# Slot one-hots a tile ahead, reordered first loads and centrings, and four expert walks with four weight buffers in a transformer block

**Profiler page.** The page is one execution under the profiler, slowest core; times in us unless marked ns, Lnnn a source line. Parts: engine busy times, 40 slices in busy tenths (PEclk is TensorE's granted clock), DMA queues, the critical chain, the costliest instruction groups (busy, mean ns, idle before and its releaser), DMA issues.

```text
span 2526.5 us, 33205 instructions; the slowest of 8 cores (2487.4 to 2526.5 us)
## 1 busy us (share of the span) xinstructions
PE 2276.0 (90%) x11317; PEld 1065.8 (42%) x11543; DVE 1057.9 (42%) x1789; ACT 841.7 (33%) x1361; POOL 573.4 (23%) x540
## 2 busy tenths in 40 slices
PE   2899998677889997959799998999999999999998
PEld 1355544333334443424344444444444444444443
DVE  1767779555478871212122222204233140423314
ACT  1243433222378872313233332332221313222130
POOL 2003332222444412213122222202111020211102
PEclk8899999899899998979899999999999999999999
DMA  8385654222439649697746546743223141322312
GB/s 197 87 174 129 138 129 89 62 63 49 72 72 159 134 134 173 153 109 143 172 118 159 128 115 139 149 119 117 67 84 108 45 140 42 117 67 84 109 59 84
DMA packets 188149, 283.41 MB, mean 112 GB/s; under 512 B 88080, under 2 KB 113040, under 8 KB 184784
## 3 DMA queue, kind: packets, MB, share of 16 engines
q0 software_dynamic: 58496, 116.97, 26.6%
q1 hardware_dynamic: 129488, 164.31, 21.8%
HBM read 467.84 MB, written 71.04 MB: 213 GB/s over the span
## 4 chain that ended last, share of the span: by engine, by line
PE 75%; DMA 9%; DVE 6%; issue 3%; SPq 2%; POOL 2%; ACT 1%; DVEq 0%; POOLq 0%; ACTq 0%
PE pb L894 18%; PE pb L912 17%; PE pb L564 13%; DMA wrb<-wr,widx 7%; PE pb L792 6%; PE pb L841 5%; PE pb L748 4%; PE pb L806 4%; PE pb L704 4%; PE pb L860 2%; DVE bst L968 1%; POOL ohl L1770 1%; PE pb L829 1%; DVE kp L993 1%; DVE fk L1002 1%
## 5 line engine op out<-in xcount | busy, mean ns | idle before, releaser
L894 PE MATMUL pb<-h2t,fc 128*128 128x512 bf16 x2008 | 443.8, 381 | 6.1 <-DVE h2t L1414 3.8
L912 PE MATMUL pb<-fc,ge 128*128 128x512 bf16 x2006 | 441.0, 379 | 2.2
L894 PEld LDWEIGHTS pb<-h2t,fc 128*128 128x128 bf16 x2048 | 201.0, 98 | 247.7 <-issue 7.9
L912 PEld LDWEIGHTS pb<-fc,ge 128*128 128x128 bf16 x2048 | 200.4, 98 | 241.6
L1691 ACT ACTIVATE ge<-pb,f1c 128x512 bf16<-128x512 f32 x256 | 175.9, 687 | 295.6 <-PE pb L894 295.6
L564 PE MATMUL pb<-wk,xt 128*128 128x512 bf16 x993 | 248.6, 402 | 25.9 <-DVE wk L957 22.8
L564 PE MATMUL pb<-wv,xt 128*128 128x512 bf16 x998 | 231.8, 381 | 4.0 <-DVE wv L957 2.3
L841 PE MATMUL pb<-wrb,xgt 128*128 128x512 bf16 x612 | 162.0, 405 | 76.2 <-DMA wrb<-wr,widx 75.2
L1434 DVE SCALAR_TENSOR_TENSOR th<-th,acc 128x1024 f32<-128x1024 f32 x32 | 39.1, 1223 | 381.3 <-ACT th L1702 381.3
L1911 POOL TENSOR_TENSOR tt<-tt,y1d 128x1024 f32<-128x1024 f32 x32 | 67.8, 2118 | 525.5 <-DVE tt L1440 525.5
L1858 POOL DMA_INDIRECT wrb<-wr,widx x79 | 78.4, 992 | 476.5 <-PE pb L829 475.9
(11 more groups left out here) (191 smaller groups left out, 2837.1 us busy)
## 6 DMA issues: line engine op xcount, KB each, us to landing
xb<-x SPq DMA_DIRECT2D x64, 512.0 KB, 4.4
xt<-xT POOLq DMA_DIRECT2D x24, 1024.0 KB, 13.1
yr_d<-yr SPq DMA_DIRECT2D x79, 256.0 KB, 2.2
xo<-x SPq DMA_DIRECT2D x32, 512.0 KB, 3.5
out<-xo SPq DMA_DIRECT2D x32, 512.0 KB, 2.6
xn_d<-xn SPq DMA_DIRECT2D x32, 256.0 KB, 2.6
y_d<-y SPq DMA_DIRECT2D x32, 256.0 KB, 4.2
h_d<-h SPq DMA_DIRECT2D x32, 256.0 KB, 3.3
```

The lines of the kernel that those rows point to most:

```text
L894: last = t.matmul(pb[m % 4][:, :], fc1.ap()[:, c * HID + o * 128:c * HID + o * 128 + 128], h2t.ap()[:, c * 512:(c + 1) * 512], start=c == ...
L912: last = t.matmul(pb[4 + 2 * (i % 2) + h][:, :], ge.ap()[:, k * 512 + q * 128:k * 512 + q * 128 + 128], fc2.ap()[:, k * D + h * 512:k * D ...
```

**Timings so far.**

| | us |
|---|---|
| median of 3 runs (lowest, highest) | 2582.69 (2524.02, 2710.48) |
| the profiled execution, its own time | 2528.1 |
| its span on the slowest core (core 6) | 2526.5 |
| spans of the 8 cores | 2487.4, 2503.3, 2495.5, 2507.7, 2496.3, 2503.8, 2526.5, 2493.6 |
| TensorE busy | 2276.0 (90%) |
| VectorE, ScalarE, GpSimd busy | 1057.9, 841.7, 573.4 |
| granted TensorE clock, mean of core 6 | 0.963 |

**Computes.**

```python
xn = layernorm(x)
# s: attention and MLP
q, k, v = split(layernorm(xn) @ qkv_w.T);  q = elu(q) + 1;  k = elu(k) + 1
kv = einsum('bhnd,bhne->bhde', k, v);      ksum = sum(k, axis=2)
a = einsum('bhnd,bhde->bhne', q, kv) / (einsum('bhnd,bhd->bhn', q, ksum) + 1e-6)
y1 = xn + a @ proj_w.T + proj_b
s = y1 + gelu(layernorm(y1) @ fc1_w.T + fc1_b) @ fc2_w.T + fc2_b
# g: shared experts and the two best routed experts of each token
out = sum_n (silu(xn @ wg_s[n]) * (xn @ wu_s[n])) @ wd_s[n]
p = softmax(xn @ router_w);  w, idx = top_k(p, 2);  w = w / (sum(w) + 1e-9)
out += sum_e comb[e] * (silu(xn @ wg_r[e]) * (xn @ wu_r[e])) @ wd_r[e]
return x + s * silu(out)
```

**Change tried.** First loads: x tiles 0 to 2 are loaded ahead of the router weights and wvT, GpSimd's second block of xT later; half of the casts of wk go to VectorE; both key centrings stand ahead of the statistics of x, and the banks and units of the first tiles are reordered for it. One-hots: they are made in tile T for matmuls in tile T+1, in eight buffers, and the factor pair (tile number, row number) moves from `slot_high` to `slot_low`, with two matmuls of 80 columns for one of 160. Routed tiles: four walks of 22, 22, 14 and 21 tiles with four weight buffers; the first three weight gathers and two token gathers are issued at step 67 of the query stage; fc1 is loaded in 16 halves. The rows of kv times the projection are spread over six steps in place of four.

```diff
-UNITS = [("k_mean", 0, 0), ("k_mean", 0, 1), ("k_bias", 0, 0), ("k_bias", 0, 1), ("rw_mean", 0, 0)]
-UNITS += [("k", t, h) for h in range(2) for t in range(4)]
+UNITS = [("k_mean", 0, 0), ("k_bias", 0, 0), ("k_bias", 0, 1), ("k_mean", 0, 1)]
+UNITS += [("k", t, 0) for t in range(4)]
+UNITS += [("k", 0, 1), ("k", 1, 1), ("rw_mean", 0, 0), ("k", 2, 1), ("k", 3, 1)]
...
-WALKS = [0, 27, 53]
-TILE = [WALKS[s % 3] + s // 3 for s in range(RT)]
+WALK_LEN = [22, 22, 14, 21]
+WALKS = [sum(WALK_LEN[:b]) for b in range(4)]
+STEPS = [(b, r) for r in range(max(WALK_LEN)) for b in range(4) if r < WALK_LEN[b]]
+TILE = [WALKS[b] + r for b, r in STEPS]
+BUF = [b for b, r in STEPS]
+SHORT_END = STEPS.index((2, WALK_LEN[2] - 1))
+LAST_USE = {}
+for _s, (_b, _r) in enumerate(STEPS):
+    LAST_USE[_s] = STEPS.index((_b, _r - 1)) if _r else None
+FC1_AT = {8 + 4 * n: n for n in range(12)}
+FC1_AT.update({SHORT_END + 3 + 4 * n: 12 + n for n in range(4)})
+KV_ROWS = {6: (0, 3), 7: (3, 6), 8: (6, 9), 9: (9, 12), 10: (12, 14), 11: (14, 16)}
...
-    ohl = [Zo.alloc(f"ohl{i}", [128, 128], BF16) for i in range(4)]
-    ohh = [Zo.alloc(f"ohh{i}", [128, 160], BF16) for i in range(4)]
+    ohl = [Zo.alloc(f"ohl{i}", [128, 256], BF16) for i in range(8)]
+    ohh = [Zo.alloc(f"ohh{i}", [128, 80], BF16) for i in range(8)]
...
-    wrb = [Zc.alloc("wrb0", [128, 6144], BF16)]
+    wrb = [Zc.alloc(f"wrb{i}", [128, 6144], BF16) for i in range(2)]
+    wrb += [Mem(nc, yreg + 48 * KB, yreg + 64 * KB).alloc("wrb2", [128, 6144], BF16)]
+    xg = [Zc.alloc(f"xg{i}", [128, D], BF16) for i in range(4)]
+    wrb += [Zc.alloc("wrb3", [128, 6144], BF16)]
...
-        load_x(0)
+        for t in range(3):
+            load_x(t)
         e.dma_start(out=_t3(rwf.ap(), 16), in_=_rows(rw)).then_inc(
             *count("rw_load", "rw_loaded", by=16))
-        load_x(1)
         for k in range(8):
             e.dma_start(out=wf_at("v", k), in_=wvT[k * 128:(k + 1) * 128, :]).then_inc(
                 *count(f"wv_load{k}", "wv_loaded", k, by=16))
-        load_x(2)
...
-            if IDS_AT <= tile < IDS_AT + 16:
-                for n in range(4 * (tile - IDS_AT), 4 * (tile - IDS_AT) + 4):
+            if IDS_AT < tile < IDS_AT + 17:
+                for n in range(4 * (tile - IDS_AT) - 4, 4 * (tile - IDS_AT)):
                     w.wait_ge("slot_low", n)
                     w.wait_ge("slot_high", n)
-                    t.matmul(pb[7][:, 260:420], ohl[n % 4].ap(), ohh[n % 4].ap(), start=False,
-                             stop=False).then_inc(*count("pe", "ids", n))
+                    for part in range(2):
+                        last = t.matmul(pb[7][:, 260 + 80 * part:340 + 80 * part],
+                                        ohl[n % 8].ap()[:, part * 128:(part + 1) * 128],
+                                        ohh[n % 8].ap(), start=False, stop=False)
+                    last.then_inc(*count("pe", "ids", n))
...
+        for k in range(1, 8, 2):
+            w.wait_ge("wk_loaded", k)
+            v.tensor_copy(wk.ap()[:, k * D:(k + 1) * D], wf_at("k", k)).then_inc(
+                *count("dve", "wk_cast", k))
...
         centre("k", 0)
-        centre_router()
-        for t in range(3):
-            stats(t)
+        centre("k", 1)
+        stats(0)
         keys(0, 0)
-        centre("k", 1)
+        stats(1)
         features(0, 0)
         norm(0)
+        keys(1, 0)
+        stats(2)
+        features(1, 0)
+        keys(2, 0)
+        norm(1)
+        keys(0, 1)
+        features(2, 0)
+        keys(1, 1)
+        norm(2)
+        features(0, 1)
+        centre_router()
         stats(3)
...
-            if n >= 4:
-                w.wait_ge("ids", n - 4)
+            if n >= 8:
+                w.wait_ge("ids", n - 8)
             elif n == 0:
                 w.wait_own()
-            a = ohh[n % 4].ap()
-            h = small(high)[:, i:i + 1]
-            v.tensor_scalar(a[:, 0:80], row.ap()[:, R_J:R_J + 80], h, float(i), op0=ALU.is_equal,
-                            op1=ALU.mult).then_inc(*count("dve"))
-            v.tensor_scalar(a[:, 80:160], row.ap()[:, R_J:R_J + 80], h, c_of(C_PCOL),
-                            op0=ALU.is_equal, op1=ALU.mult).then_inc(*count("dve", "slot_high", n))
+            v.tensor_scalar(ohh[n % 8].ap(), row.ap()[:, R_J:R_J + 80], small(high)[:, i:i + 1], None,
+                            op0=ALU.is_equal).then_inc(*count("dve", "slot_high", n))
...
-        w.wait_ge("wk_loaded", 7)
-        load_xt(1)
         for k in range(8):
+            if k == 4:
+                load_xt(1)
             w.wait_ge("wv_loaded", k)
...
-            if n >= 4:
-                w.wait_ge("ids", n - 4)
-            g.tensor_scalar(ohl[n % 4].ap(), iotab.ap(), rsm.ap()[:, low * 32 + i:low * 32 + i + 1],
-                            None, op0=ALU.is_equal).then_inc(*count("pool", "slot_low", n))
+            if n >= 8:
+                w.wait_ge("ids", n - 8)
+            a = rsm.ap()[:, low * 32 + i:low * 32 + i + 1]
+            g.tensor_scalar(ohl[n % 8].ap()[:, 0:128], iotab.ap(), a, float(i), op0=ALU.is_equal,
+                            op1=ALU.mult).then_inc(*count("pool"))
+            g.tensor_scalar(ohl[n % 8].ap()[:, 128:256], iotab.ap(), a, c_of(C_PCOL),
+                            op0=ALU.is_equal, op1=ALU.mult).then_inc(*count("pool", "slot_low", n))
...
+        def gather_weights(j):
+            if LAST_USE[j] is not None:
+                w.wait_ge("routed_down", LAST_USE[j], 1)
+            elif j == 0:
+                w.wait_ge("fq", NG * 8 - 1)
+            elif j == 3:
+                w.wait_ge("y1_stored", NO - 4)
+                w.wait_ge("h2", NO - 4)
...
+            if s == 67:
+                gather_tokens(0)
+                gather_weights(0)
+                gather_weights(1)
+                gather_weights(2)
+                gather_tokens(1)
...
-        gather_tokens(0)
-        gather_tokens(1)
-        for j in range(RT):
-            gather_weights(j)
+        gather_weights(3)
+        for j in range(RT):
+            if j >= 4:
+                gather_weights(j)
             if j + 2 < RT:
                 gather_tokens(j + 2)
-            if j >= 4 and j % 4 == 0 and j // 4 - 1 < 8:
-                c = j // 4 - 1
+            if j in FC1_AT:
+                c, h = FC1_AT[j] // 2, FC1_AT[j] % 2
                 w.wait_ge("proj", 2 * NO - 1)
-                g.dma_start(out=fc1.ap()[:, c * HID:(c + 1) * HID],
+                g.dma_start(out=fc1.ap()[:, c * HID + h * 2048:c * HID + h * 2048 + 2048],
...
```

More of the change, by code:

```diff
@@ L264, in write_program @@
     rq = Mem(nc, zw, zr).alloc("rq", [128, 80 * 16], F32)
-    Zo = Mem(nc, zw + 6 * KB, zw + 10 * KB)
-    ohl = [Zo.alloc(f"ohl{i}", [128, 128], BF16) for i in range(4)]
-    ohh = [Zo.alloc(f"ohh{i}", [128, 160], BF16) for i in range(4)]
+    Zo = Mem(nc, zw + 6 * KB, zw + 12 * KB)
+    ohl = [Zo.alloc(f"ohl{i}", [128, 256], BF16) for i in range(8)]
+    ohh = [Zo.alloc(f"ohh{i}", [128, 80], BF16) for i in range(8)]
     Za = Mem(nc, zr, ztop)
@@ L324, in write_program @@
     Zc = Mem(nc, zr, ztop)
-    wrb = [Zc.alloc("wrb0", [128, 6144], BF16)]
+    wrb = [Zc.alloc(f"wrb{i}", [128, 6144], BF16) for i in range(2)]
+    wrb += [Mem(nc, yreg + 48 * KB, yreg + 64 * KB).alloc("wrb2", [128, 6144], BF16)]
+    xg = [Zc.alloc(f"xg{i}", [128, D], BF16) for i in range(4)]
+    wrb += [Zc.alloc("wrb3", [128, 6144], BF16)]
     xgt = [Zc.alloc(f"xgt{i}", [128, D], BF16) for i in range(2)]
-    xg = [Zc.alloc(f"xg{i}", [128, D], BF16) for i in range(4)]
     sr = [Zc.alloc(f"sr{i}", [128, 256], BF16) for i in range(2)]
     mr = [Zc.alloc(f"mr{i}", [128, 256], BF16) for i in range(2)]
-    wrb += [Zc.alloc(f"wrb{i}", [128, 6144], BF16) for i in (1, 2)]
     sgs = [Zc.alloc(f"sgs{i}", [128, 512], BF16) for i in range(2)]
@@ L540, in tensor @@
                 rhs = wk.ap()[:, k * D + h * 512:k * D + h * 512 + 512]
-                t.matmul(pb[h][:, :], grep.ap()[:, k * 128:(k + 1) * 128], rhs,
+                t.matmul(pb[3 * h][:, :], grep.ap()[:, k * 128:(k + 1) * 128], rhs,
                          start=k == 0, stop=k == 7).then_inc(*count("pe", "mean", "k", k, h))
-                t.matmul(pb[2 + h][:, :], brep.ap()[:, k * 128:(k + 1) * 128], rhs,
+                t.matmul(pb[1 + h][:, :], brep.ap()[:, k * 128:(k + 1) * 128], rhs,
                          start=k == 0, stop=k == 7).then_inc(*count("pe", "bias", "k", k, h))
@@ L547, in tensor, with router_mean @@
             count.same(("unit", "k_bias", 0, h), ("bias", "k", 7, h))
[L548 to L553, removed]
+        def router_mean():
+            w.wait_ge("rw_loaded")
+            bank = free(("rw_mean", 0, 0))
+            for k in range(8):
+                last = t.matmul(bank[:, 0:16], onesf.ap(), rwf.ap()[:, k * 16:(k + 1) * 16],
+                                start=k == 0, stop=k == 7)
+            last.then_inc(*count("pe", "unit", "rw_mean", 0, 0))
         def product(kind, tile, h):
```

(114 more changed lines are left out.)

**Forecast.** TensorE was taken to bound the kernel, 2276.0 of 2526.5 us busy; minus 17, 45 and 35 us sum to 97 us, core 6 at 2430 us. With another core ending last, 2438 us was predicted, range 2405 to 2505.

**Outcome.** New time over old: 0.9671, so faster.

The changed kernel takes 2445.45 us (median of 4 runs, 2437.35 to 2456.33); the kernel before took 2558.6 us (median of 4). The ratio is 0.9671 (95% interval 0.9598 to 0.9745), faster by 3.3%. The profiled execution spans 2445.7 us on its slowest core, now core 4; the eight spans have a mean of 2407.5 us, where it was 2501.7 us: 94 us less.

A forecast was written before the change was run, and what follows sets the result against it.

The forecast's parts named there:

- the sum for core 6: Whole kernel on core 6: start, slot one-hots and routed stage together win 97 us, giving 2430 us.
- Start, minus 17 us: First loads: TensorE's 22.84 us wait for the second key centring shrinks; value centring begins about 17 us earlier.
- One-hots, minus 45 us: Slot one-hots made a tile ahead: 50 of 55.4 us of TensorE waits go, less about 5 us; minus 45 us.
- the price of 5 us: Slot one-hots: 64 more small matmuls with their weight loads cost about 5 us.
- Routed part, minus 35 us: Routed stage: half of TensorE's 75.2 us of gathered-weight waits credited, minus 35 us; early gathers gain about a step.
- The later part: Routed stage after its start: a changed expert's weights are asked for one step sooner; half the waits credited.
- Another core will end last: Slowest core: core 3, at 2507.7 us, wins less of the gathers, so another core ends last at 2438 us.
- The strongest other way: GpSimd's doubled one-hots delay every tile, four gathers crowd transposes, stores and fc1 halves: 2495 us; within 2% had 0.11.

**Why the prediction held, and where its steps did not.**

The main cause of the 3.3% is the slot one-hots, with the start behind them. With the one-hots alone the kernel ran at 0.9743 of the time before and reached its queries 60.5 us earlier; with the start alone the queries came 17.7 us earlier; the changed kernel with its old routed part put back ran at 0.9659, as fast as with the new one (0.9671). The predicted 2438 us met 2445.45 us, but two of its three terms were off, in opposite directions, and so were the sum for core 6 and the allowance for another core that ends last.

- **Start, minus 17 us: held.** The step was that x ahead of wvT and both centrings ahead of the statistics remove TensorE's wait of 23 us, and that VectorE's own work gives part of it back. Alone it moved the queries by 17.7 us on average, and by 14.9 us on core 6, for which the term was worked out.
- **One-hots, minus 45 us: mechanism right, term too small by 15 us.** Predicted was 50 us of the 55 us of waits gone, less 5 us for extra matmuls. Measured were 42 us of waits gone and 60.5 us in all. Left out was the clock: the one-hots' 64 waits, one of 11.0 us and the others of 3.1 us and less, stood between the matmuls of each tile, the granted clock was 0.91 there, and with most of the waits gone it was 0.99; on core 2 that made the key matmuls about 12 us shorter. The 0.91 stood in the trace before. The Trainium skill, "TensorE: Matmul & The Clock Gate", part on the HAM clock gate, says that the throttled state is the default and activity releases it; the trace agrees, with ten groups of 16 matmuls at 4.84 to 5.30 us behind the waits and 3.62 us without them. And the price of 5 us had the wrong sign: the 128 one-hot matmuls in a row kept TensorE busy 6.3 us less than the 64 that stood alone.
- **Routed part, minus 35 us: this step failed at the start of the stage.** The prediction said that four gathers going out some 20 us earlier gain about a step there. They lost 24.5 us on average: while three 3 MB gathers were in flight, the 256 KB stores of y1 and of the MLP's input took 21 to 28 us at the median in place of 2, and the first SiLU waits for them. With the early gathers taken out, the changed kernel's first routed matmul came 24.4 us sooner and the whole kernel took 2418.15 us; with one gather early and the others behind the stores, it came 7.6 us sooner than in the kernel before, which is the step that was meant. The later part, half of the weight waits from one more step of lead, was right: without the early gathers these waits went from 50.5 to 25.1 us on average, and the routed tiles took 29 us less (32 us on core 6). The early gathers took 12 us more off the tiles. The net of the whole part is 16 us on average, and nothing that the slowest core showed.
- **"Another core will end last": held in kind, far too small in size.** The step was that a core with fewer gather waits to win would end last, 8 us behind core 6; core 3 was named. It was core 4, which won 26 us of gather waits (49.5 to 23.3 us) where core 6 won 64 us (75.2 to 10.8 us), and on which a store issued 20 us late cost TensorE 18.9 us more. It ended 45 us behind core 6.
- **The strongest other way** had two halves. GpSimd's doubled one-hots as the wait of every tile did not come (some 10 us of waits). Gathers crowding the stores did.

So 17.7 + 60.5 + 16 = 94 us, and the mean span fell by 94 us. That the sum of 97 us for core 6 lies so near is partly luck: core 6 itself fell by 126 us, from 2526.5 to 2400.6 us, 29 us more than the sum, and core 4 took back 45 us of it where the prediction allowed 8. An early transfer is not free because its own buffer is free: what was missing in the sum was the other traffic at that moment, and who waits for it.

**What to carry to other kernels.**

Short waits spread through a stage can cost more than their sum: here 42 us of waits were worth 60.5 us, with 12 us by the clock, whose granted mean there was 0.91, and 6 us by small matmuls that stood alone. Add both shares before sizing the gain. Before a large gather is issued earlier, list the small transfers then in flight and what reuses their memory; here one gather of 3 MB beside them gained 8 us and three cost 24 us. When spans differ between cores, judge a part by the mean of its stage as well as by the slowest core, since one late transfer on one core hides 20 us won on all.

**What the runs showed of the hardware.**

**Small stores beside large gathers.** By the packet records of core 4, 856 to 905 us, the gathers moved packets of 12,288 bytes at a median of 1.16 us each, the stores packets of 2,048 bytes at 84 ns. A 256 KB store has 128 of them, 8 on each of 16 engines; 8 turns behind a gather packet are about 9 us, and two such stores in a row about 19 us (an estimate from these durations; 21.1 and 27.9 us were seen). The two queues took 86.3% and 13.2% of the engines' time there, the gathers' first. The Trainium skill, "DMA: Bandwidth & Descriptors", section on queues, rings and completion order, says that an engine takes turns between its queues packet by packet; the sizes and shares seen here fit that, since with turns by packet the queue with the large packets takes most of the time. The arbitration itself was not tested.

**Issuing a DMA transpose held SyncE for tens of microseconds.** SyncE's timeline in the changed kernel, core 4:

```profile
1018.42 45.30 SPq L440 DMA_TRANSPOSE xnt<-xn_d  x4
1063.87 0.95 SPq L463 DMA_DIRECT2D yr_d<-yr  x2
```

and in all engines' timeline, what waited for the store behind it:

```profile
1066.50 0.60 ACT L1688 ACTIVATE yr<-pb 128x512 bf16<-128x512 f32 x1 [21.62 <-DMA yr_d<-yr]
...
1068.15 0.37 PE L871 MATMUL pb<-identb,mr 128*128 128x128 bf16 x2 [18.85 <-ACT xgt L1681]
```

The store was not slow; it was issued late, because it stands behind four transposes on the same queue. One transpose's issue took 1.5 us at the median and 30.7 us at most on this core. The same is seen on the slowest core of other kernels (longest issue 38.4 us before, 34.4 us with the start alone, 30.3 us with the one-hots alone, 32.1 us without the routed part), and on core 7 with one early gather three transposes spanned 78.27 us and TensorE waited 63.3 us. The longest fall in the stretch where the walks change experts; four weight gathers that took 15 to 29 us to land were in flight at the one shown. But one of 11.6 us stands at 722 us on this core, before any weight gather is issued, so these gathers are not the only thing that holds an issue. What does was not tried.
